# Recommender tower on one core: eight plain couples of field pair 11 regrouped as quads, two halves-additions by DMA, one by VectorE

## What was changed

In couple order, the eight couples of pair 11 with pairs 2 to 9 are no longer plain (four groups) but quads (four couples of first halves and four of second halves, two groups). So there are 47 groups in place of 49, still 124 couples and still 124 rows of sums. There are now 15 quad groups in place of 13. The halves of the first two are added by GpSimd-issued DMAs that accumulate (1 MB each, from half into prod), issued behind gathers 93 and 97 of 0 to 103; those of the last one are added by VectorE behind its last product; the other twelve stay with GpSimd's tensor_tensor. The last four plain groups before the quads are summed singly, one every four couples (after couples 58, 62, 66, 70); the first three quad groups are summed thirteen couples behind their products. With these lags four groups are still left for the end; of the first layer's blocks 2 and 3, block 2 now stands ahead of them. The ring of second halves holds 8 in place of 6. The dense layers' weights are loaded with weight group 12 in place of 10, and the transposes by VectorE stand at other couples.

```diff
+EARLY_QUADS = range(1, (QUAD_FROM - 1) // 2)
...
-    _pairs = [(_q, PAIR, _p, None) for _p in range(_q - _q % 2)]
+    _pairs = [(_q, PAIR, _p, None) for _p in range(_q - _q % 2) if _q + 1 < QUAD_FROM or _p // 2 not in EARLY_QUADS]
...
-for _q in range(QUAD_FROM, PAIRS, 2):
+for _q in range(QUAD_FROM - 2, PAIRS, 2):
...
+    if _q < QUAD_FROM:
+        _quads = [(_q + 1, _n) for _n in EARLY_QUADS]
...
-P_RING, H_RING = 12, 6
+P_RING, H_RING = 12, 8
...
-LAG, QUAD_LAG, BURST = 3, 10, 2
+LAG, QUAD_LAG, DMA_LAG, BURST = 3, 10, 13, 2
+ADD_BEHIND = [93, 97]
+BY_DMA = len(ADD_BEHIND)
+LAST_QUADS = max(g for g in range(NG) if GROUPS[g][1])
+def lag(g):
+    return DMA_LAG if g in QUAD_GROUPS[:BY_DMA + 1] else QUAD_LAG if g in QUAD_GROUPS else LAG
+ALONE_AFTER = {26: 58, 27: 62, 28: 66, 29: 70}
...
-    while _ready < NG and ends(_ready) + (QUAD_LAG if GROUPS[_ready][1] else LAG) <= _k + 1:
+    while _ready < NG and ALONE_AFTER.get(_ready, ends(_ready) + lag(_ready) - 1) <= _k:
...
-WEIGHTS_AT = 10
+WEIGHTS_AT = 12
...
-BLOCKS_BEFORE = {11: 48, 12: 55, 13: 62, 14: 69, 15: 76}
+BLOCKS_BEFORE = {11: 47, 12: 55, 13: 63, 14: 71, 15: 76}
...
         def wait_for_addition(engine, d):
-            engine.wait_ge(added, 2 * (d + 1))
+            if QUAD_GROUPS[d] == LAST_QUADS:
+                engine.wait_ge(added_last, 2)
+            elif d < BY_DMA:
+                engine.wait_ge(added_by_dma[d], 16)
+            else:
+                engine.wait_ge(added, 2 * (d - BY_DMA + 1))
...
+            def add_by_dma(d):
+                first = GROUPS[QUAD_GROUPS[d]][0]
+                to, of = home(first), home(first + 2)
+                pool.wait_ge(prod_done, first + 4)
+                pool.dma_start(prod[:, to:to + 2, :], half[:, of:of + 2, :], accum_op=ALU.add).then_inc(
+                    added_by_dma[d], 16)
...
+                    if at in ADD_BEHIND:
+                        add_by_dma(ADD_BEHIND.index(at))
-            for g in QUAD_GROUPS:
+            for g in QUAD_GROUPS[BY_DMA:-1]:
...
+            for i in range(2):
+                first = GROUPS[LAST_QUADS][0] + i
+                to, of = prod[:, home(first), :], half[:, home(first + 2), :]
+                dve.wait_ge(prod_done, first + 3)
+                nc.vector.tensor_tensor(to, to, of, ALU.add).then_inc(added_last, 1)
...
+            pe.wait_ge(prod_done, NC)
+            for c in range(CHUNKS - 1):
+                layer1(2, c, start=(c == 0))
             burst(LAST_GROUPS)
-            for m in (2, 3):
-                for c in range(CHUNKS - 1):
-                    layer1(m, c, start=(c == 0))
+            for c in range(CHUNKS - 1):
+                layer1(3, c, start=(c == 0))
```

More of the change, by code:

```diff
@@ L103 @@
     _quads = [(_k, _n) for _k in (_q, _q + 1) for _n in range(_q // 2)]
+    if _q < QUAD_FROM:
+        _quads = [(_q + 1, _n) for _n in EARLY_QUADS]
     for _i in range(0, len(_quads), 2):
         _group([(_k, QUAD, _n, _half) for _half in range(2) for _k, _n in _quads[_i:_i + 2]], 4)
-    _plain += _mixed(_q) + _mixed(_q + 1)
+    if _q >= QUAD_FROM:
+        _plain += _mixed(_q) + _mixed(_q + 1)
 for _i in range(0, len(_plain), 2):
@@ L151 @@
     _ready = _next
-    while _ready < NG and ends(_ready) + (QUAD_LAG if GROUPS[_ready][1] else LAG) <= _k + 1:
+    while _ready < NG and ALONE_AFTER.get(_ready, ends(_ready) + lag(_ready) - 1) <= _k:
         _ready += 1
     _ready = min([_ready] + [g for g in range(_next + 1, NG) if GROUPS[g][2] != GROUPS[_next][2]])
-    if _ready - _next >= (1 if GROUPS[_next][1] else BURST) or _ready > _next and _ready < NG and (
+    if _ready - _next >= (1 if GROUPS[_next][1] or _next in ALONE_AFTER else BURST) or _ready > _next and _ready < NG and (
             GROUPS[_ready][2] != GROUPS[_next][2]):
@@ L332, in tower @@
         added = sem("added")
+        added_last = sem("added_last")
+        added_by_dma = [sem(f"added_by_dma_{d}") for d in range(BY_DMA)]
         summed = sem("summed")
```

## The program it belongs to

```python
e = jnp.stack([tbl_f[ids[:, f]] for f in range(32)], axis=1)     # 512 x 32 x 64, f32
row, col = np.triu_indices(32, k=1)                              # 496 pairs of fields
z = jnp.einsum('bni,oni,bno->bn', e[:, row], kernel, e[:, col])  # 512 x 496
h = jnp.concatenate([z, dense_ctx], axis=1)                      # 512 x 512
h = jnp.maximum(h @ W_top1 + b_top1, 0.0)                        # 512 x 512
h = jnp.maximum(h @ W_top2 + b_top2, 0.0)                        # 512 x 256
y = h @ W_top3                                                   # 512 x 1
```

## Where the time went without the edit

| | |
|---|---|
| time, median of 3 runs | 222.5 us (221.93 to 223.69) |
| profiled execution, its own time / its span | 222.07 us / 220.3 us |
| granted TensorE clock | 1.0 throughout |
| PE busy | 213.4 us (97%) |
| DVE busy | 165.5 us (75%) |
| POOL busy | 161.1 us (73%) |
| L653, sums: 49 groups of 8 instructions | 48.1 us |
| L598, products: 72 + 26 + 26 of 128x1024 | 1213 to 1219 ns each |
| L433, additions on POOL: 26 | 60.4 us, 2355 ns each |

### Its profile

One profiled execution on the slowest core, in us unless ns is written; L12 is line 12 of the kernel. 1 busy time (PEld: TensorE's weight loads), 2 busy tenths in 40 slices (PEclk: granted clock), 3 DMA queues, 4 the chain that ended last, 5 costly groups with the idle time before them and its releaser, 6 DMA issues.

```text
span 220.3 us, 2938 instructions
## 1 busy us (share of the span) xinstructions
PE 213.4 (97%) x1141; PEld 77.6 (35%) x1141; DVE 165.5 (75%) x161; ACT 48.6 (22%) x72; POOL 161.1 (73%) x134
## 2 busy tenths in 40 slices
PE   7998999999889999999999999999999999999996
PEld 2353533333323333333333333233333333333441
DVE  3687577888775878789989899999998999910112
ACT  4987651420411060100300220000005100004210
POOL 4778777777777777777777778999999999940000
PEclk9999999999999999999999999999999999999999
DMA  5981144544144253413654456983031000000000
GB/s 141 219 293 31 24 98 136 151 109 121 38 114 119 39 151 89 118 24 80 167 141 153 109 123 198 321 227 106 1 95 46 4 0 0 0 0 3 0 0 0
DMA packets 13334, 20.86 MB, mean 95 GB/s; under 512 B 4093, under 2 KB 6275, under 8 KB 13192
## 3 DMA queue, kind: packets, MB, share of 16 engines
q1 hardware_dynamic: 9672, 16.74, 26.1%
q0 software_dynamic: 3328, 3.41, 8.0%
q10 hardware_dynamic: 320, 0.52, 0.9%
HBM read 15.94 MB, written 1.05 MB: 77 GB/s over the span
## 4 chain that ended last, share of the span: by engine, by line
PE 69%; POOL 21%; issue 7%; DMA 2%; DVE 0%
PE t_ps L698 41%; POOL rows L424 21%; PE z_ps L653 17%; PE t_ps L713 5%; PE t_ps L735 3%; PE tr_ps L713 2%; DMA rows<-table,idx 1%; PE tr_ps L620 1%; DMA idx<-ids 1%; PE z_ps L743 0%; PE tr_ps L743 0%; DVE rows L610 0%
## 5 line engine op out<-in xcount | busy, mean ns | idle before, releaser
L424 POOL DMA_INDIRECT rows<-table,idx x104 | 100.4, 966 | 33.8 <-issue 31.4
L698 PE MATMUL t_ps<-e_pair,k_sb 64*128 64x512 f32 x496 | 117.1, 606 | 0.9 <-ACT e_pair L473 0.7
L598 DVE TENSOR_TENSOR prod<-t_ps,e_pair 128x1024 f32<-128x1024 f32 x72 | 83.5, 1216 | 21.3 <-PE t_ps L698 21.2
L698 PEld LDWEIGHTS t_ps<-e_pair,k_sb 64*128 64x128 f32 x496 | 43.9, 186 | 73.1 <-issue 41.0
L433 POOL TENSOR_TENSOR prod<-prod,half 128x1024 f32<-128x1024 f32 x26 | 60.4, 2355 | 0.1
L653 PE MATMUL z_ps<-prod,const 128*32 128x512 f32 x392 | 48.1, 599 | 0.0
L598 DVE TENSOR_TENSOR half<-t_ps,e_quad 128x1024 f32<-128x1024 f32 x26 | 30.7, 1219 | 1.0 <-PE t_ps L698 0.9
L598 DVE TENSOR_TENSOR prod<-t_ps,e_quad 128x1024 f32<-128x1024 f32 x26 | 30.5, 1213 | 0.0
L473 ACT COPY e_pair<-tr_ps 128x512 f32<-128x512 f32 x10 | 5.9, 588 | 87.9 <-PE tr_ps L620 85.0
L489 ACT COPY e_pair<-e_pair 64x512 f32<-64x512 f32 x32 | 19.8, 617 | 18.1 <-DMA e_pair<-scratch 17.0
L653 PEld LDWEIGHTS z_ps<-prod,const 128*32 128x32 f32 x392 | 9.8, 109 | 29.8 <-issue 16.8
(11 more groups left out here) (39 smaller groups left out, 67.7 us busy)
## 6 DMA issues: line engine op xcount, KB each, us to landing
k_sb<-kernel_t SPq DMA_DIRECT2D x15, 512.0 KB, 3.8
e_quad<-e_pair SPq DMA_DIRECT2D x56, 64.0 KB, 2.5
rows<-table,idx POOLq DMA_INDIRECT x104, 2.6
scratch<-rows SPq DMA_DIRECT2D x4, 256.0 KB, 3.6
e_pair<-scratch SPq DMA_DIRECT2D x16, 64.0 KB, 2.1
w_sb<-w SPq DMA_DIRECT2D x1, 1024.0 KB
half<-table SPq DMA_DIRECT2D x4, 224.0 KB
w_sb<-w SPq DMA_DIRECT2D x1, 512.0 KB
```

The costliest lines, as they stand in the source:

```text
L424: nc.gpsimd.indirect_dma_start(out=rows[:, i // 2, t, EMBED * (i % 2):EMBED * (i % 2 + 1)], out_offset=None, in_=tables[f], in_offset=bass ...
L598: nc.vector.tensor_tensor(ring[:, home(k)].rearrange("p (n b) -> p n b", n=2), t_ps[:, k % T_RING], meets, ALU.mult).then_inc(prod_done, 1)
L698: last = nc.tensor.matmul(t_ps[:, k % T_RING, bank, :], k_sb[side, k % (K_RING * K_GROUP), :], e_pair[side, pair, :], start=True, stop=True)
```

## A guess before measuring

TensorE was taken to bound the kernel, with VectorE also full in the quad stretch. Two spared sums save 1.85 us, GpSimd's later additions leave about 0.4 to 0.6 us: 222.5 - 0.5 = 222.0 us, range 220.2 to 224.0 us.

## Measured

The kernel now needs 1.6% more time.

| | before | after |
|---|---|---|
| time, median of 6 runs | 222.53 us (221.86 to 223.69) | 226.5 us (225.64 to 228.25) |
| ratio after / before, 95% interval | | 1.0158 (1.0119 to 1.0198) |
| profiled execution, its own time / its span | 222.07 / 220.3 us | 226.39 / 224.6 us |
| mean granted TensorE clock | 1.0 | 0.992 |
| PE busy, share of the span | 213.4 us, 97% | 213.4 us, 95% |

The kernel became slower by 1.6%, some 4 us. TensorE is busy as long as before although it makes 47 sums in place of 49 (L696, 46.8 us in place of 48.1): the couples took 118.4 us in place of 117.1, some of them at a lower clock. Two parts of the page show where to look. The slices first: PE's 4 and PEclk's 6 in the same neighbourhood are new, and the DMA engines are full (9, 9, 9) just there.

What follows compares the result with a forecast made beforehand.

Steps and rivals of the forecast that it cites:

- The two spared sums: On TensorE: two of 49 sums removed, claimed to save 1.85 us.
- spreading the last plain sums: On TensorE, before the quads: claimed only to move work, with no time saved or added.
- VectorE's four products: In the quad stretch: some 4.7 us on VectorE against TensorE's 4.63 us, so both engines are full there.
- The two DMAs cost GpSimd's issue time and nothing else: On GpSimd: two issues of 0.94 + 0.30 us each, together 2.5 us, delay its own additions.
- The sum that gave 222.0 us: Whole kernel: of 1.85 us saved about 0.4 to 0.6 us is left, 222.5 - 0.5 = 222.0 us.
- the strongest way to the other side: Gathers 94 and 95 land late, VectorE stalls before couple 71: 2 us added, 224.5 us; slower by over 1%: 0.15.
- GpSimd's late start of its own additions: Before the sum after couple 85: additions start 2.5 us later, eating 2.5 us slack; TensorE then follows at 4.65 us per group.
- VectorE's two extra additions: On VectorE near the end: about 2.4 us, claimed to fit beside the first layer's blocks.
- the tail: At the kernel's end: claimed to stay, with four groups still summed there in 3.57 us.

## Afterwards

### Why the prediction was wrong

The main cause of the measured 4 us: a 1 MB accumulating DMA was issued on GpSimd's queue ahead of the last two of the eight gathers that bring pair 14's rows, and they waited for its 8.3 us. Those rows came 6.8 to 7.2 us after issue in place of 2.6, VectorE stood still 2.84 us before it could transpose them, in a stretch in which VectorE and TensorE both have no slack, and TensorE idled 3.05 us and was granted half its clock for a few microseconds after. With a single such addition behind gather 93 the kernel took 227.5 us, with the same addition two gathers later 222.6 us, with no addition by DMA 221.95 us, and with plain copies of the same size at the same two places 221.55 us. So it took both, the place ahead of the gathers and the time that accumulation adds.

- **The two spared sums are worth 1.85 us, and spreading the last plain sums only moves work.** Too much by a quarter. With the DMA additions left out the ratio is 0.9937, 1.4 us, and the trace of that run reaches the sum after couple 85 1.49 us sooner, counted from the sum after couple 54. The prediction's own rows give this number: a sum of two groups at once takes 1.85 us, of one group alone 1.00 us. In that stretch five sums of two and one of one (10.25 us) became one of two and seven of one (8.85 us), which spares 1.40 us. (VectorE's four products, put at 4.7 us beside TensorE's 4.63, follow each other in 4.63 us, 146.40 to 151.03 us: their recorded times overlap. That both engines are full there was right.)
- **The two DMAs cost GpSimd's issue time and nothing else (the step that failed).** The sum that gave 222.0 us charged them with two issues of 1.24 us on GpSimd and put at nothing what their transfer does to the gathers issued behind them. The runs show that the loss lies there: 8.3 us of transfer, rows 2.84 us too late for VectorE, and 4.9 us between one addition ahead of the two gathers (227.5 us) and behind them (222.6 us).
- **Gathers 94 and 95, the last two of pair 14, land late behind the addition, 2 us, 224.5 us.** This was named as the strongest way to the other side, with the right gathers and the right couple, and was what happened. It was given too small a chance and too small a price. That there was no slack could have been read from the rows: the weight loads of 512 KB landed after 3.8 us and copies of 64 KB after 2.5, so 1 MB comes to some 5.3 us (an estimate along that line); issued near 122.5 us it lands near 128, and VectorE transposed pair 14 at 128.41 us in the kernel before. What no row could show is what accumulation adds. Plain copies, the first of which took 5.0 us, did no harm (221.55 us); the first addition took 8.3 us.
- **GpSimd's late start of its own additions eats the gain.** The delay was sized about right, 2.5 us: the last gather ended 2.9 us later than in the run without the DMAs. But it was not what cost the time. In the changed kernel the group summed after couple 85 was ready at 138.26 + 4 x 2.32 = 147.5 us and summed at 150.84 us, as TensorE was later still. Without the wait of 2.84 us and the 1.4 us lost at the lower clock that sum would have come near 146.6 us, 0.9 us before the group was ready (an estimate from these rows). So this loss was hidden behind a larger one, and how large it would be by itself stays open: with plain copies, so with both issues, though of 0.58 us each, the kernel took no more than without them (ratios 0.994 and 0.9937), and the intervals of 0.4% to either side leave room for most of a microsecond.
- **The price missed the clock.** A wait of TensorE was counted once. After 3.05 us without work its granted clock was 0.97, 0.50 and 0.67 in the next three stretches of 2 us (0.50 is the lower level, 1.2 of 2.4 GHz), and three couples took 4.80 us. With three useless matmuls put into the gap the clock stayed at 1.0, the same couples took 3.39 us and the kernel 225.0 us, against 226.5.
- **The sum, in the two traces.** The changed kernel's span is 5.4 us above that of the run without DMA additions. 3.97 us are there by the transpose of pair 14 (1.04 us of this was there before the additions, from gathered rows that came later in that execution; 2.84 us is the wait), and 1.43 us are added behind it, as much as the three couples lost at the lower clock (4.80 - 3.39 = 1.41 us). Against the kernel before, the regrouping gives back 1.1 us of span (220.3 to 219.2), which leaves 4.3.
- **VectorE's two extra additions and the tail.** Right: they ran beside the first layer's blocks (197.65 to 200.0 us) and the last sums came after at 204.05 us.

The page "DMA: Bandwidth & Descriptors" of the Trainium skill, section "Two DMAs through the same engine are not ordered", says that within one queue of a DMA engine descriptors start in their order; the trace with one addition ahead of the two gathers agrees: from 126 to 130 us GpSimd's queue moved 84 packets, and all of them were the addition's. Its section "Issuing engines are not separate DMA queues" says that what sync, scalar and gpsimd start ends up on the same 16 engines and interleaves; in the changed kernel SyncE's copies of 64 KB into e_quad took 5.7 to 7.7 us to land beside the additions, which agrees. Its fit for this path (2.0 us plus the bytes over 436 GB/s, section "Anatomy of one DMA — SWDGE (gpsimd) path") would give 4.4 us for 1 MB, an estimate from that page; in this kernel's traffic the two plain copies took 5.0 and 7.7 us, and the additions 8.2 to 13.2 us.

### What to carry to other kernels

Before a large transfer is put on a queue, write down what is issued behind it on that queue and when each is needed; a place two small transfers later can be worth more than the change was to gain (4.9 us here, against 1.4). An accumulating transfer is to be priced by itself, not as a copy of its size (8.3 against 5.0 us). Then look at what the other queues must deliver in the same 10 us: the second trap, the two large additions 3.6 us apart, cost 7.8 us more than none (229.7 against 221.95 us). And a wait of TensorE in a stretch without slack is to be priced with what its clock does after it.

### What the runs showed of the hardware that had not been expected

- A DMA from SBUF to SBUF of 1 MB that accumulates took 8.2 us alone (behind gather 93) and 10.7 us (behind 95), 8.3 and 10.0 us for two 6.2 us apart and 9.1 and 13.2 for two 3.6 us apart; the first two as plain copies took 5.0 and 7.7 us. The DMA engines' share was 0.98 to 1.07 over 124 to 136 us while they moved only some 220 GB/s; in the run with copies it was 0.92 to 0.97 over 128 to 136 us at 233 to 320 GB/s. An 8 KB packet held its DMA engine about 0.7 us while adding (84 of them and 92.4% of 16 engines' 4 us) and about 0.38 us while copying (87, and 103.8% of 2 us in the run with copies).
- GpSimd was held 1.02 us to issue an accumulating DMA and 0.58 us for a plain one.
- TensorE's granted clock fell after idle times of 3.05 us (changed kernel), 2.56 us (one addition behind gather 93) and 5.49 us (both, the first behind gather 95), in the last of them still within the idle time, in the two others 1.1 and 0.4 us after work began again. It did not fall after 0.98 us (with the useless matmuls) or 1.74 us (one addition behind gather 95). The TensorE page of the Trainium skill ("TensorE: Matmul & The Clock Gate", "What's actually happening") has an idle engine at 1.2 GHz, the level seen in these stretches.
